# Four layers on eight cores: reordered first stage, clamps on GpSimd, full-width expert tiles, and a weight's total moved behind the gate's turn

### Which function is being tuned?

```python
tf    = sigmoid(sum(cond))
decay = exp(-exp(w)) * (0.5 + 0.5 * tf)
ek, ekv = exp(min(k, 30)), exp(min(k, 30)) * k
nf, df = forward scans of ekv, ek   # a = a * decay + input
nb, db = backward scans of the same
euk   = exp(min(u + k, 30))
num, den = nf + nb - ekv + euk * k, df + db - ek + euk
mix   = sigmoid(x) * num / max(den, 1e-8) * (0.8 + 0.2 * tf)
```

```python
# layer 0: shared expert + 8 routed experts (inner size 176), the best 2 of them weighted
shared = silu(y @ w_shared1) @ w_shared2
routed = sum(comb[:, e:e+1] * (silu(y @ w1[e]) @ w2[e]) for e in range(8))
# layer 1: rms norm, gamma, activations rounded to 8 bits, weight to -1, 0, 1 by its mean |W|
# layer 2: the same rounding twice around silu, gelu and layer norm, 256 -> 1024 -> 256
# layer 3: gelu(y @ g0) * (y @ g1) @ w_linear in 8-bit floats
```

### Which lines change?

In the first stage VectorE runs the four forward scans of layer 0 first (denominator and numerator, two chunks each), then the four backward scans, and then the combination with the logarithm of the denominator. The clamp of the second half of `k` moves from VectorE to GpSimd. The clamp of `u + k` before the exponential becomes a clamp of the exponential on GpSimd, and the clamps there have two bounds. The two gamma tiles are built after the products of the first stage. One TensorE warm-up product goes, and the copies of `x` into the down bank are spread. In the expert stage the second shared tile has the full 128 rows: the rest of its down weight is set to zero, and the two SiLUs of the shared tiles become one. All spread products run in one group before the up product of routed tile 7. The total of the first weight moves from between the down products to behind the turn of the gate, its mean and inverse behind the gamma product on VectorE, and its rounding on GpSimd behind the rms. On ScalarE the sum of the first piece of the 1 MB weight (`weights_abs(1)`) moves behind the reciprocal and the table load.

```diff
 
         ps = ctx.enter_context(nc.psum_tensor("ps", [P, 8, 512], F32))
 
-        up_ps = [ps[:, 0, 0:TOK], ps[0:SHORT, 0, TOK:2 * TOK]] + [
+        up_ps = [ps[:, 0, 0:TOK], ps[:, 0, TOK:2 * TOK]] + [
             ps[:, 1 + r // PER_BANK, (r % PER_BANK) * TOK:(r % PER_BANK + 1) * TOK] for r in range(ROUTED)]
         SPREAD_BANKS = (4, 5, 0)
         spread_ps = [ps[:, SPREAD_BANKS[r // PER_BANK], (r % PER_BANK) * TOK:(r % PER_BANK + 1) * TOK]
...
                 sp.dma_start(up_w[:, at], w_up[:, at]).then_inc(ld_up[b], 16)
                 if b == 1:
                     sp.dma_start(pick_bits[:], pick).then_inc(ld_const, 16)
+            sp.wait_ge(dn_zeroed, 1)
             sp.dma_start(dn_w[0:SHORT, UPT - 1], w_dn_short).then_inc(ld_dn[0], 16)
             for b in range(UP_BANKS):
                 if b == UP_BANKS - 1:
...
                 ins.then_inc(pool_step, 1)
                 pool.wait_ge(pool_step, n_step[0])
 
+            def cap_rest():
+
+                pool.wait_ge(ld_rest, 16)
+                nc.gpsimd.tensor_scalar(k_min_rest[:], k_rest[:], LIMIT, LOWEST, ALU.min, ALU.max).then_inc(k_min_r, 1)
+
             def row_kv(n, k):
 
                 pool.wait_ge(ek_ready, n + 1)
...
                 nc.gpsimd.tensor_tensor(row[:, :, 1, at], row[:, :, 0, at], k, ALU.mult).then_inc(kv_ready, 1)
 
             def cap_bonus(l):
-                pool.wait_ge(bonus_exp, 1 + CH * l)
-                nc.gpsimd.tensor_scalar(bonus[:, l, :, 0], bonus[:, l, :, 0], CEILING, None, ALU.min).then_inc(
+                pool.wait_ge(bonus_exp, CH * (l + 1))
+                nc.gpsimd.tensor_scalar(bonus[:, l, :, 0], bonus[:, l, :, 0], CEILING, 0.0, ALU.min,
+                                        ALU.max).then_inc(
                     bonus_cap, 1)
 
             def bonus_kv(l):
-                if l:
-                    pool.wait_ge(bonus_cap, l)
-                else:
-                    pool.wait_ge(bonus_exp, 1)
+                pool.wait_ge(bonus_cap, l + 1)
                 nc.gpsimd.tensor_tensor(bonus[:, l, :, 1], bonus[:, l, :, 0], k_own[:], ALU.mult).then_inc(bonus_v, 1)
 
             def add_bonus(l, k, scans):
-                pool.wait_ge(bonus_cap, l)
+                pool.wait_ge(forward, scans)
                 if k:
                     pool.wait_ge(bonus_v, l + 1)
-                pool.wait_ge(forward, scans)
+                else:
+                    pool.wait_ge(bonus_cap, l + 1)
                 nc.gpsimd.tensor_tensor(mix[:, l, :, k], mix[:, l, :, k], bonus[:, l, :, k], ALU.add).then_inc(
                     bonus_in, 1)
 
...
             nc.gpsimd.memset(y_tok[1][:, C:C + 1], (C * L1_NORM_EPS) ** 0.5)
             nc.gpsimd.memset(y_tok[2][:, C:C + 1], (C * L2_EPS) ** 0.5)
             nc.gpsimd.memset(hid[:, HID:HID + 1], (HID * L2_EPS) ** 0.5).then_inc(memset_done, 1)
-            pool.wait_ge(ld_heads, 16)
-            for c in range(CH):
-                nc.gpsimd.tensor_scalar(wide_gamma[:, c], idf, gamma[:, c:c + 1], None, ALU.mult).then_inc(gamma_done, 1)
             row_kv(0, k_own[:])
+            cap_rest()
+            cap_bonus(0)
             row_kv(1, k_rest[:])
             bonus_kv(0)
+            pool.wait_ge(ld_heads, 16)
+            for c in range(CH):
+                nc.gpsimd.tensor_scalar(wide_gamma[:, c], idf, gamma[:, c:c + 1], None, ALU.mult).then_inc(gamma_done, 1)
             cap_bonus(1)
             bonus_kv(1)
 
...
             add_back(2, 0, 2, den_sum)
             add_bonus(1, 1, 5 * CH + 1)
             add_back(1, 1, 3, num1_sum)
+            pool.wait_ge(sumsq, 1)
+
+            nc.gpsimd.tensor_tensor(s_(0, RR), s_(0, SS), half[:, 0:1], ALU.pow).then_inc(rms, 1)
             ternary(0)
-            pool.wait_ge(sumsq, 1)
-
-            nc.gpsimd.tensor_tensor(s_(0, RR), s_(0, SS), half[:, 0:1], ALU.pow).then_inc(rms, 1)
             inverse_root(0)
             ternary(1, slice(0, HID))
             ternary(1, slice(HID, 2 * HID))
...
 
             tables_of = nc.scalar.preload_act_table_set
             nc.scalar.dma_start(heads[:], heads_in).then_inc(ld_heads, 16)
+            tables_of(LN_EXP)
             nc.scalar.dma_start(x_ch[:], x_in).then_inc(ld_x, 16)
-            tables_of(LN_EXP)
             act_e.wait_ge(ld_heads, 16)
-            link(nc.scalar.activation(dec0[:, 0], wu[:, 0], ACT.Exp))
+            nc.scalar.activation(dec0[:, 0], wu[:, 0], ACT.Exp).then_inc(act_step, 1)
+            act_e.wait_ge(cond_sum, 1)
+            nc.scalar.activation(tf[:, 1:2], tf[:, 0:1], ACT.Exp, scale=-1.0).then_inc(exps, 1)
+            n_step[0] += 1
+            act_e.wait_ge(act_step, n_step[0])
             act_e.wait_ge(memset_done, 1)
             nc.scalar.activation(dec0[:, 1], dec0[:, 0], ACT.Exp, scale=-1.0, bias=half[:, 3:4]).then_inc(exps, 1)
-            act_e.wait_ge(cond_sum, 1)
-            nc.scalar.activation(tf[:, 1:2], tf[:, 0:1], ACT.Exp, scale=-1.0).then_inc(exps, 1)
             act_e.wait_ge(k_min, 1)
             nc.scalar.activation(row[:, :, 0, 0:TOK], k_min_own[:], ACT.Exp).then_inc(ek_ready, 1)
-            act_e.wait_ge(k_min, 2)
+            bonus_of(0)
+            act_e.wait_ge(k_min_r, 1)
             nc.scalar.activation(row[:, :, 0, TOK:], k_min_rest[:], ACT.Exp).then_inc(ek_ready, 1)
-            act_e.wait_ge(shifted, CH)
-            nc.scalar.activation(bonus[:, 0, :, 0], bonus[:, 0, :, 0], ACT.Exp).then_inc(bonus_exp, 1)
             act_e.wait_ge(ld_x, 16)
 
             link(nc.scalar.activation(t0[:], xT, ACT.Exp, scale=-1.0))
             nc.scalar.activation(t0[:], t0[:], ACT.Ln, scale=0.5, bias=half[:, 0:1]).then_inc(tanh0, 1)
             act_e.wait_ge(out_scale, 1)
-            link(nc.scalar.activation(log_scale, out_half, ACT.Ln))
+            n_step[0] += 1
+            nc.scalar.activation(log_scale, out_half, ACT.Ln).then_inc(act_step, 1)
 
             act_e.wait_ge(den0, 1)
             nc.scalar.activation(den0_ps, den0_ps, ACT.Ln).then_inc(den0_log, 1)
             bonus_of(1)
             act_e.wait_ge(den0_cap, 1)
+            act_e.wait_ge(act_step, n_step[0])
             nc.scalar.activation(gates[:, 0], den_log[:], ACT.Exp, scale=-1.0, bias=log_scale).then_inc(recip0, 1)
             bonus_of(2)
             bonus_of(3)
...
                                  bias=top8[:, 0, 1:2]).then_inc(share, 1)
             tables_of(SILU)
             act_e.wait_ge(up_done, 1)
-            for k in range(SHARED):
-                n = P if k < SHARED - 1 else SHORT
-                nc.scalar.activation(h[0:n, k], up_ps[k], ACT.Silu).then_inc(act_done, 1)
+            nc.scalar.activation(h[:, 0:SHARED].rearrange("p k t -> p (k t)"), ps[:, 0, 0:SHARED * TOK],
+                                 ACT.Silu).then_inc(act_done, 1)
             for b in range(UP_BANKS):
                 act_e.wait_ge(up_done, b + 2)
                 r = bank_tiles(b)
...
                                      ps[:, 1 + b, 0:len(r) * TOK], ACT.Silu).then_inc(act_done, 1)
             weights_abs(0)
             tables_of(LN_EXP)
-            weights_abs(1)
             act_e.wait_ge(den_sum, 2)
             recip(mix[:, 1:3, :, 0], mix[:, 1:3, :, 0])
             tables_of(GELU)
+            weights_abs(1)
 
             act_e.wait_ge(down_done, 1)
             nc.scalar.activation(t_tok[:], down_ps, ACT.Tanh, scale=0.5).then_inc(tanh_ready, 1)
...
 
                 after(sent(ins))
 
-            def shift(l, c):
-
-                nc.vector.tensor_scalar(bonus[:, l, c, 0], k_own[:, c], wu[:, 1, col(l, c):col(l, c) + 1], LIMIT,
-                                        ALU.add, ALU.min).then_inc(shifted, 1)
-
             def decay(l, c, n):
                 return dec[:, col(l, c):col(l, c) + 1].broadcast_to([P, n])
 
...
                                         saturate=False).then_inc(w8_gate, 1)
 
             nc.vector.memset(ones[:], 1.0).then_inc(ones_set, 1)
+            nc.vector.memset(dn_w[:, UPT - 1], 0.0).then_inc(dn_zeroed, 1)
 
 
             dve.wait_ge(ld_own, 16)
             nc.vector.tensor_scalar(k_min_own[:], k_own[:], LIMIT, None, ALU.min).then_inc(k_min, 1)
             dve.wait_ge(ld_heads, 16)
             nc.vector.tensor_reduce(tf[:, 0:1], cond, AX.X, ALU.add).then_inc(cond_sum, 1)
-            shift(0, 0)
-            shift(0, 1)
-            dve.wait_ge(exps, 2)
+            dve.wait_ge(exps, 1)
             link(nc.vector.tensor_scalar(tf[:, 2:3], tf[:, 1:2], 1.0, None, ALU.add))
             link(nc.vector.reciprocal(tf[:, 3:4], tf[:, 2:3]))
+            dve.wait_ge(exps, 2)
             nc.vector.scalar_tensor_tensor(dec, dec0[:, 1], tf[:, 3:4], dec0[:, 1], ALU.mult, ALU.add).then_inc(
                 decays, 1)
-            dve.wait_ge(ld_rest, 16)
-            nc.vector.tensor_scalar(k_min_rest[:], k_rest[:], LIMIT, None, ALU.min).then_inc(k_min, 1)
 
             dve.wait_ge(decays, 1)
             dve.wait_ge(ek_ready, 1)
             scan_forward(0, 0)
```

(120 more changed lines are left out.)

### Where does the old version spend its time?

The page is one execution under the profiler, slowest core; times in us unless marked ns, Lnnn a source line. Parts: engine busy times, 40 slices in busy tenths (PEclk is TensorE's granted clock), DMA queues, the critical chain, the costliest instruction groups (busy, mean ns, idle before and its releaser), DMA issues.

```text
span 57.2 us, 1000 instructions; the slowest of 8 cores (55.6 to 57.2 us)
## 1 busy us (share of the span) xinstructions
PE 47.4 (83%) x321; PEld 39.4 (69%) x322; DVE 44.9 (79%) x126; ACT 38.1 (67%) x74; POOL 24.7 (43%) x47
## 2 busy tenths in 40 slices
PE   2999999999999999989473728499999696999910
PEld 2997899989897588759341512299999464778700
DVE  1049996698999999676757798999999978999520
ACT  0835859397145915998941997989999898759000
POOL 4729907303978786220709480007007893000000
PEclk9999999999999999999999655555579999999999
DMA  0596999999999999999799999887300000000002
GB/s 0 131 240 135 255 271 292 318 302 264 364 349 346 296 326 338 272 229 260 218 246 315 286 281 326 286 309 298 143 11 0 0 0 0 0 0 0 0 0 92
DMA packets 2985, 11.16 MB, mean 195 GB/s; under 512 B 476, under 2 KB 1164, under 8 KB 2212
## 3 DMA queue, kind: packets, MB, share of 16 engines
q1 hardware_dynamic: 2692, 10.92, 64.1%
q10 hardware_dynamic: 288, 0.19, 1.0%
HBM read 10.97 MB, written 0.13 MB: 194 GB/s over the span
## 4 chain that ended last, share of the span: by engine, by line
DVE 28%; DMA 27%; ACT 17%; SPq 10%; issue 6%; PE 6%; POOL 1%; ACTq 0%
DMA raw<-in_l_w 27%; ACT w_abs_out L452 6%; DVE wg L670 3%; ACT w21q L444 3%; PE ps L1127 3%; SPq L293 3%; DVE hid L831 2%; DVE hid L836 2%; DVE act L883 2%; DVE bn L824 2%; DVE z_t L816 2%; ACT L529 2%; SPq L285 2%; DVE st L655 2%; PE ps L1101 2%
## 5 line engine op out<-in xcount | busy, mean ns | idle before, releaser
L910 PE MATMUL ps<-ones 128*128 128x128 f32 x70 | 11.8, 321 | 2.1 <-DVE ones L673 1.0
L910 PEld LDWEIGHTS ps<-ones 128*128 128x128 f32 x70 | 10.5, 229 | 2.7 <-ACT t_tok L541 1.2
L616 DVE TENSOR_TENSOR_SCAN back<-row,ps 128x255 f32<-128x255 f32 x16 | 10.2, 665 | 0.0
L353 POOL TENSOR_SCALAR raw<-raw,w_inv 128x1024 f32<-128x1024 f32 (+1 forms) x5 | 5.1, 1033 | 10.7 <-DVE w_inv L639 7.5
L956 PE MATMUL ps<-y,up_w 128*128 128x128 f32 (+1 forms) x52 | 7.1, 285 | 0.0
L976 PE MATMUL ps<-dn_w,h 128*128 128x256 f32 (+1 forms) x26 | 6.5, 394 | 0.0
L956 PEld LDWEIGHTS ps<-y,up_w 128*128 128x128 f32 (+1 forms) x52 | 6.1, 186 | 0.5 <-issue 0.2
L452 ACT ACTIVATE w_abs_out<-raw 128x1024 bf16<-128x1024 f32 (+1 forms) x5 | 4.8, 963 | 2.2 <-DMA raw<-in_l_w 1.8
L612 DVE TENSOR_TENSOR_SCAN mix<-ps,row 128x128 f32<-128x128 f32 x16 | 5.7, 403 | 0.0
L976 PEld LDWEIGHTS ps<-dn_w,h 128*128 128x128 f32 (+1 forms) x26 | 4.6, 189 | 1.2 <-issue 0.7
L326 POOL TENSOR_SCALAR bonus<-bonus 128x256 f32<-128x256 f32 x3 | 2.5, 847 | 4.9 <-DVE comb L738 3.3
(11 more groups left out here) (176 smaller groups left out, 110.5 us busy)
## 6 DMA issues: line engine op xcount, KB each, us to landing
raw<-in_l_w SPq DMA_DIRECT2D x2, 1024.0 KB, 16.3
gate_raw<-in_w_gate SPq DMA_DIRECT2D x2, 1024.0 KB, 27.0
rows<-in_rows_in SPq DMA_DIRECT2D x1, 1024.0 KB, 23.0
lin_raw<-in_w_lin SPq DMA_DIRECT2D x1, 1024.0 KB, 30.6
up_w<-in_w_up SPq DMA_DIRECT2D x1, 688.0 KB, 7.5
dn_w<-in_w_dn SPq DMA_DIRECT2D x1, 640.0 KB, 10.5
up_w<-in_w_up SPq DMA_DIRECT2D x1, 512.0 KB, 8.7
dn_w<-in_w_dn SPq DMA_DIRECT2D x1, 512.0 KB, 11.9
```

The costliest lines, as they stand in the source:

```text
L353: nc.gpsimd.tensor_scalar(raw[i][:, part], raw[i][:, part], w_inv[:, i:i + 1], ROUND, ALU.mult, ALU.add).then_inc(w_round, 1)
L616: return nc.vector.tensor_tensor_scan(back[:, BACK_OF[l], c, k, 0:T - 1][:, ::-1], row[:, c, k, 1:T][:, ::-1], decay(l, c, T - 1), 0.0, AL ...
L910: nc.tensor.matmul(ps[:, bank, 0:P], ones[:], ones[:], start=True, stop=True)
```

### How long did it take before?

| what | before |
|---|---|
| time, median of 3 runs | 58.82 us |
| time of the profiled execution | 59.0 us |
| its span on the slowest core (core 4) | 57.2 us |
| spans of the 8 cores | 55.6 to 57.2 us |
| busy in the span: TensorE, VectorE, ScalarE, GpSimd | 83%, 79%, 67%, 43% |
| granted TensorE clock, mean of core 4 | 0.911 |
| TensorE busy from 4 to 10 us / granted clock | 5.88 of 6.00 us / 1.00 |
| TensorE busy from 30 to 38 us / granted clock | 4.48 of 8.00 us / 0.62 |
| GpSimd, sum of denominators of layer 2 (L347) | 20.18, 0.73 us long |
| ScalarE, logarithm of the reciprocal of layers 1 and 2 (L438) | 23.13, 0.61 us long |
| VectorE, the gate of layer 1 (L628) | 24.63, after 0.73 us of waiting for ScalarE |
| GpSimd, gamma tiles (L378) | 3.87, 1.21 us for both |
| VectorE, clamps of `u + k` (L603) | 3.96, 0.60 us for both |
| chain that ended last, by engine | VectorE 28%, DMA 27%, ScalarE 17% |

### Faster or slower?

Run time went down by 1.0%.

The kernel after takes 58.16 us (median of 20 runs, 57.9 to 58.49); the kernel before, in as many runs beside it, 58.74 us (58.43 to 59.33). The ratio is 0.9895 (95% interval 0.9871 to 0.9919), so 0.6 us less. 58.1 us were forecast.

A forecast was written before the change was run, and what follows sets the result against it. The prediction took ScalarE's late weight wait, with TensorE ending close by, to bound the expert stage. Its terms, -0.9 + 0.15 + 0.1, came to about -0.7 us: 58.1 us, range 57.5 to 58.7.

The forecast's parts named there:

- The sum behind the reciprocal takes 0.9 us off ScalarE: End of expert stage: summing the 1 MB weight after reciprocal and table load lets ScalarE finish about 0.9 us earlier.
- ScalarE's 1.82 us wait for the weight: End of expert stage: ScalarE waits 1.82 us for the 1 MB weight landing at 22.05 us, before sum and reciprocal.
- TensorE loses only the total, 0.22 us: Expert stage: the total between the down products goes, 0.22 us, so TensorE would end near 24.7 us.
- The tanh near 24.9: End of expert stage: ScalarE's tanh could start near 24.9 us, where it started at 25.81 before.
- The first stage costs 0.1 us: First stage: the first outputs, at 9.77 us before, come at about 9.9, 0.1 us later.
- 0.15 us is given back behind the tanh: After the expert stage: total before the gamma product and first ternary pass after the rms cost 0.15 us.
- The way to a slower kernel that the forecast named: First-stage TensorE gaps lower its clock; up products lose some 2 us, giving 60.2 us; slower by over 1%: 0.08.

### Why the prediction came out right in its number, and where its steps failed

**The main cause.** Two parts of the change make most of the gain, and they need each other. The first is the second shared tile, which had 48 columns and 48 rows and now has 128. With this alone the down products end 14.26 us after y0 (the first output of the first stage) and not 14.96. The second sum of denominators, which ScalarE's reciprocal needs, is ready 0.3 us earlier as well (10.83 for 11.14 us), because VectorE's scans stand behind two steps that take results of TensorE from behind the narrow up products: its copy of the transposed routing weights starts 4.48 us after y0 and not 4.69, its first multiplication by the spread ones 5.79 us and not 6.10. The second part is ScalarE's sum of the 1 MB weight, moved behind the reciprocal and the table load: with the sum ahead of it, a weight that lands late holds the reciprocal back. Full width alone measured 0.9957 of the time before (0.9914 to 1.0001), the moved sum alone 1.0003 (0.9973 to 1.0032), both together 0.992 (0.9884 to 0.9955), and the whole change 0.9895 (0.9871 to 0.9919). That the width needs the sum beside it is shown in the traces, where the tanh of the eight cores starts 14.30 to 15.53 us after y0 with width alone and 14.60 or 14.61 us with both; the times alone don't resolve it, since their intervals overlap. Whether the last quarter of a per cent is real, and belongs to the grouped spread products, the moved total or the new first stage, is open.

**"The sum behind the reciprocal takes 0.9 us off ScalarE": the step that failed.** The forecast took nearly all its gain from moving the sum of the 1 MB weight. ScalarE's 1.82 us wait for the weight was read on one core, the slowest of that execution, and taken for the stage. On the other seven cores the tanh started 0.04 to 0.11 us after TensorE's last down product, so that an earlier ScalarE could gain no more than that; on core 1 ScalarE waited 0.78 us for TensorE. Moved by itself the sum left the time at 58.77 us beside 58.78. Where the weight is early the move even costs ScalarE time, since the sum then stands between the table load and the tanh: with the sum put back in the kernel after, early cores start the tanh 14.34 us after y0, in the kernel after 14.50 to 14.57; in the kernel before with the full width it is 14.61 us with the move and 14.30 without it. What it buys is that no core falls behind: the range of the cores is 14.34 to 15.89 us with the sum put back. With the sum put back five of ten executions measured 0.9933 of the time before (0.9896 to 0.997), and in the other five one core took 57.2 to 59.8 us without a lower granted clock; the median of all ten was 58.81 us. Once the products are shorter the move is thus worth between 0.4% and the whole gain.

**"TensorE loses only the total, 0.22 us": mis-sized.** The forecast counted one term for TensorE's expert stage, the total of the first weight that leaves the down products. The total did cost 0.22 us there, but the stream from y0 to the last down product went from 14.96 to 13.83 us, 1.13 us less. The full width gave 0.70 of it, 0.4 in the down products (20 instructions in 4.58 us, for 4.98) and 0.3 in the up products (24 in 2.92 us, for 3.24). The rest is the total and the grouped spread products. The narrow tile was a term that the forecast put at nothing, as the number of products stays the same; the records of single down products show starts 0.31 us apart around the 48-row ones and 0.22 us elsewhere.

**"The tanh near 24.9": 0.3 to 0.4 us later than it came.** In it ScalarE's chain of reciprocal, table load and sum was summed rightly, from the denominators on: 3.72 us forecast with small gaps on top, 3.76 measured from the reciprocal's start to the tanh. It started from the old time of the denominators, which the wide tile moved by 0.3 us and the whole change by 0.4. In the kernel after the tanh starts at 24.48 us on core 4, the core that was read before, and at 24.64 us on the slowest core.

**"The first stage costs 0.1 us": right on the cores that nothing else holds, and without a measured effect on the time.** From VectorE's clamp of `k` to y0 three cores took 6.14 to 6.16 us before; the least is now 6.30. The other five took 6.4 to 7.3 us before, as the second half of `k` came late or TensorE was not yet at its later pace; after the change all but one core take 6.30 to 6.44 (the one 6.84). The forecast read only core 4, one of the three, and had TensorE at full clock throughout; on the others its pace doubled at up to 7.27 us. With the old first stage under everything else the kernel took 58.09 us, with the new one 58.16; the two cannot be told apart.

**"0.15 us is given back behind the tanh": 0.08 measured.** The moved total and the later ternary pass were to cost this in layer 1. From the start of the tanh to the end of the new `x` of layer 1 it is 5.38 us before and 5.46 after. The way to a slower kernel that the forecast named, gaps of TensorE in the first stage and a lower clock in the expert stage, did not come: from y0 to the tanh the granted clock is 1.00 on all cores.

So that 58.1 us came close to 58.16 is in good part luck: a gain of ScalarE that seven of eight cores could not have stood in the sum for one of TensorE that was overlooked, and the two are alike in size because ScalarE's chain, which was summed rightly, limits both.

### What carries over to other kernels?

Look at every core before a wait is called the bound (here one of eight had it): the slowest core of one execution may be the odd one, and what sets the stage is what ends last on the cores that agree. Where two engines end within 0.1 us of each other, a change of one alone can give nothing; find out what each would reach without the other, and expect the gain of both together. On TensorE a product with fewer rows or columns than its neighbours can cost more than a padded one, here 0.7 us for one tile in thirteen.

### What did the runs show of the hardware?

- The two instructions with 48 rows and the two full ones behind them started 0.31 to 0.32 us after their predecessors, where full ones start 0.22 us apart. The spread products, with 24 rows, had a similar edge: of the down product right behind them the second instruction starts 0.32 us after the first, and 0.22 us after it when the group stands elsewhere. The Trainium skill (TensorE: Matmul & The Clock Gate, "Why this matters for your kernels") has a single product of few rows take as long as one with 128; in the length of a record that agrees (0.38 and 0.48 us, both with 48 rows and with 128), in the distance of the starts it does not, and the measurement decides. The Trainium skill (TensorEngine Tiling (Array Packing), "Key Properties") says that a change of the tiling mode drains the engine; the longer distances at the 48-row products would fit that, but no run here shows that they change the mode, or separates a drain from a weight load that is not overlapped.
- Early in the run TensorE's instructions came at about half their later pace: on core 5 of the kernel before the warm-up ones of 128x128 start 0.21 us apart, and from 6.89 us on such instructions start 0.11 us apart. The profile's granted clock reads 1.00 for this stretch only because the trace has no clock record in it. The first record, of 1.00, begins at 6.79 us on this core, and where the granted clock is 0.5, after 31 us, the distance is 0.21 us again. So by its pace the stretch is at the lower of the two levels (1.2 and 2.4 GHz). On the eight cores the first record begins at 4.48 to 7.27 us. On the four where it begins after 6.2 us, y0 starts 4.98 to 5.84 us after the clamp of the second half of `k`, and 4.77 us after it at the least. A second half of `k` that lands late moves y0 as well. In the kernel without the third warm-up the first record begins at 3.93 to 7.23 us, a range as wide.
- A clamp of 128x256 on GpSimd took 0.85 us with one bound and 0.40 us with two, beside 0.6 us for products of 128x128 with a factor per partition. The forecast had taken about 0.5 us for the one with two bounds. That the second bound is the reason was not tested apart.
- In one execution of the kernel before, the sum of the 1 MB weight's first piece started at 19.64 us on one core and at 22.07 us on another.
